# Projection in two pairs, copies of plain blocks in DRAM, and another order at the start of a layer

### Which function is being tuned?

```python
xn = layernorm(x)                                  # x: 16 x 2048 x 1024, f32
q, k, v = split(xn @ Wqkv.T + bqkv)                # 16 heads of 64; attention over the 16 positions
attn = softmax(mask + q @ k.T / 8) @ v             # mask blocks by groups of 4 positions
a = attn @ Wproj.T + bproj                         # the projection: 1024 -> 1024
h = silu((xn @ w1.T) * w1_s) * ((xn @ w2.T) * w2_s)   # 1024 -> 4096, twice
h = gelu((h @ h1.T) * h1_s)                        # 4096 -> 4096
h = gelu((h @ h2.T) * h2_s)                        # 4096 -> 4096
out = x + a + (h @ w3.T) * w3_s                    # 4096 -> 1024
```

### Which lines change?

- The projection runs in pairs 8 and 9 of h1, eight chains in each. Its first weight unit goes through the ring; the other three are loaded right behind it into `wpj`, which lies in the room of the values `v`, once the last attention product is done. The residual rows are loaded and stored one at a time, not two by two.
- In the first pass SyncE stores only the four sums of a unit of w1 and w2. The three plain quarters are copied from `wts` to `wc` in DRAM, on GpSimd's queue, three copies with each of the 32 pairs of h1 and h2. The sums are made one unit earlier.
- At the start of each layer M7 runs between the last matmul of M1 and the last one of M2. For this the sums S3 and T3 are made earlier, and the slots of the weight sums are exchanged.
- In the last layer ScalarE copies the second transposed block of the next pass one step earlier.

```diff
 PBASE = (0, 16, 32)
 NPAIR = 36
 QUARTER = ("A11", "A21", "A12", "A22")
-PROJ_AT = (8, 9, 10, 11)
+PROJ_AT = (8, 9)
 VECN = {"bqkv": 24, "bproj": 8, "w1s": 32, "w2s": 32, "h1s": 32, "h2s": 32, "w3s": 8}
...
     out = []
     for g in range(PAIRS[L]):
         out += [("L", L, g, a) for a in QUARTER]
-        if L == 0 and g in PROJ_AT:
-            out.append(("pj", PROJ_AT.index(g)))
+        if L == 0 and g == PROJ_AT[0]:
+            out.append(("pj", 0))
     return out
...
     n = PAIRS[L]
     if g == 0:
-        return [(0, "M1"), (0, "M2"), (0, "M6"), (0, "M7"), (0, "M5"), (1, "M1"), (0, "M3"), (0, "M4")]
+        return [(0, "M1"), (0, "M7"), (0, "M2"), (0, "M6"), (0, "M5"), (1, "M1"), (0, "M3"), (0, "M4")]
...
 T_BASE = (0, 16, 36)
 NTS = 52
 T_AT = [{x: i + 1 + T_BASE[L] for i, x in enumerate(T_ORDER[L])} for L in range(3)]
-WS_AT = {"S1": 1, "S3": 2, "S2": 3, "S4": 4}
-WS_SLOT = {"S1": 3, "S2": 2, "S3": 0, "S4": 1}
+WS_AT = {"S3": 1, "S1": 2, "S2": 3, "S4": 4}
+WS_SLOT = {"S1": 3, "S2": 0, "S3": 2, "S4": 1}
 
...
     vtm = zt[K_][:, :].rearrange("p (g c) -> p g c", c=1024)
+    wpj = zt[K_][:, 0:6144].rearrange("p (u c) -> p u c", c=2048)
...
                     g.wait_ge(p_u2 if two else p_u1, 4 * (j + 1))
-                    g.wait_ge(sw[i % 4], 112 * (i // 4 + 1))
+                    g.wait_ge(d_wc, 4 * (i + 1))
                 elif kind == "c":
...
-                    g.wait_ge(p_pj, 16 * t + 4 * (i + 1))
+                    g.wait_ge(p_pj, 16 * t + 4)
...
+            def quarters(i):
+
+                j, w = divmod(i, 2)
+                for m, q in (("M1", 0), ("M2", 1), ("M4", 3)):
+                    n = BLOCK_AT[4 + j, w, m]
+                    g.dma_start(out=wc_d[n // 4, :, 512 * (n % 4):512 * (n % 4 + 1)],
+                                in_=wts[U_B + i, :, 512 * q:512 * (q + 1)]).then_inc(wq, 16)
+
             for n, (t, u) in enumerate(UNITS):
...
                 if t == 1 and u == ("c", 0):
                     for i in range(4):
-                        g.wait_ge(sw[i], 112 * 8)
+                        g.wait_ge(sw[i], 64 * 8)
+                    g.wait_ge(wq, 16 * 96)
                 g.dma_start(out=raw[:, n % NRAW, :], in_=source(u)).then_inc(wl[n % NRAW], 16)
+                if t == 0 and u[0] == "L" and u[1] < 2 and u[3] == "A22":
+                    quarters(16 * u[1] + u[2])
+                if u[0] == "pj":
+                    g.wait_ge(p_av, GBASE[t] + ngr(t))
+                    for i in range(3):
+                        g.dma_start(out=wpj[:, i, :], in_=wts[U_PJ + 1 + i, :, :]).then_inc(kl[i], 16)
                 if n == 1:
...
             def store_blocks(u):
                 j, w = divmod(u, 2)
                 s.wait_ge(d_wc, 4 * (u + 1))
-                sl = slot_of(0, ("b", u))
-                for m, src in (("M1", raw[:, sl, 0:512]), ("M2", raw[:, sl, 512:1024]),
-                               ("M4", raw[:, sl, 1536:2048]), ("M5", wsum[:, u % 4, 0:512]),
-                               ("M6", wsum[:, u % 4, 512:1024]), ("M7", wsum[:, u % 4, 1024:1536]),
-                               ("M3", wsum[:, u % 4, 1536:2048])):
+                for i, m in enumerate(("M5", "M6", "M7", "M3")):
                     n = BLOCK_AT[4 + j, w, m]
-                    s.dma_start(out=wc_d[n // 4, :, 512 * (n % 4):512 * (n % 4 + 1)], in_=src).then_inc(sw[u % 4], 16)
+                    s.dma_start(out=wc_d[n // 4, :, 512 * (n % 4):512 * (n % 4 + 1)],
+                                in_=wsum[:, u % 4, 512 * i:512 * (i + 1)]).then_inc(sw[u % 4], 16)
 
...
                 load_res(t, 1)
-                for oc in range(0, 8, 2):
+                for oc in range(8):
                     store_part(t, oc)
-                    store_part(t, oc + 1)
                     if oc < 6:
                         load_res(t, oc + 2)
-                        load_res(t, oc + 3)
...
 
-            def first_two(t, L):
+            def first_three(t, L):
 
                 w1 = weights(t, L, 0, "M1")
                 bank_free(t, L, 0, "M1")
...
                     pe.wait_ge(d_h0, 64 * t + 60)
                 else:
                     pe.wait_ge(a_g, g_at(t, L - 1, 14, "21"))
-                most = 15
-                chain(t, L, 0, "M1", w1, 0, most)
+                chain(t, L, 0, "M1", w1, 0, 15)
                 w2 = weights(t, L, 0, "M2")
                 bank_free(t, L, 0, "M2")
-                chain(t, L, 0, "M2", w2, 0, most)
-                if L == 0:
-                    pe.wait_ge(d_h0, 64 * t + 64)
-                else:
+                chain(t, L, 0, "M2", w2, 0, 15)
+                if L:
                     pe.wait_ge(a_g, g_at(t, L - 1, 15, "11"))
-                chain(t, L, 0, "M1", w1, most, 16).then_inc(p_m, 1)
+                elif t:
+                    pe.wait_ge(d_h0, h_at(t, 15, "11"))
+                else:
+                    pe.wait_ge(d_h0, 61)
+                chain(t, L, 0, "M1", w1, 15, 16).then_inc(p_m, 1)
+                product(t, L, 0, "M7")
                 if L:
                     pe.wait_ge(a_g, g_at(t, L - 1, 15, "21"))
-                chain(t, L, 0, "M2", w2, most, 16).then_inc(p_m, 1)
+                else:
+                    pe.wait_ge(d_h0, 64 * t + 64)
+                chain(t, L, 0, "M2", w2, 15, 16).then_inc(p_m, 1)
 
...
             def proj(t, n):
                 oc, h = divmod(n, 2)
                 Th = TOKS[t] // 2
-                u = ("pj", oc // 2)
-                if n % 4 == 0:
-                    pe.wait_ge(*loaded(t, u))
+                w = raw[:, slot_of(t, ("pj", 0)), :] if n < 4 else wpj[:, n // 4 - 1, :]
+                if n == 0:
+                    pe.wait_ge(*loaded(t, ("pj", 0)))
+                elif n % 4 == 0:
+                    pe.wait_ge(kl[n // 4 - 1], 16 * (t + 1))
                 if n == 0:
                     pe.wait_ge(d_ao, 2 * (GBASE[t] + ngr(t)))
                 if n >= 4:
                     pe.wait_ge(d_pj, 16 * t + n - 3)
                 for k in range(CH):
                     mm = pe.matmul(out=PS[:, 4 + n % 4, 0:Th],
...
-                            first_two(t, L)
+                            first_three(t, L)
                         for i, (p, m) in enumerate(order):
-                            if g == 0 and i < 2:
+                            if g == 0 and i < 3:
                                 continue
                             if L == 0:
-                                if i == (2 if g == 0 else 0) and g < ng:
+                                if i == (3 if g == 0 else 0) and g < ng:
                                     scores(t, g)
                                 if i == 3 and 1 <= g <= ng:
                                     attend(t, g - 1)
-                                if g in PROJ_AT and i in (1, 2, 4, 5):
-                                    proj(t, 4 * PROJ_AT.index(g) + (1, 2, 4, 5).index(i))
+                                if g in PROJ_AT and i:
+                                    proj(t, 8 * PROJ_AT.index(g) + i - 1)
+                                if g in PROJ_AT and i == 6:
+                                    proj(t, 8 * PROJ_AT.index(g) + 6)
                             product(t, L, p, m)
+                            if L == 0 and g in PROJ_AT and i == 6:
+                                proj(t, 8 * PROJ_AT.index(g) + 7)
                             if L == 2 and t + 1 < NT:
...
                 if u >= 4:
-                    v.wait_ge(sw[u % 4], 112 * (u // 4))
+                    v.wait_ge(sw[u % 4], 64 * (u // 4))
                 elif u == 0:
...
+                elif name == "S1":
                     v.wait_ge(*loaded(t, ("L", L, g, "A22")))
-                elif name == "S3":
-                    v.wait_ge(*loaded(t, ("L", L, g, "A11")))
                 elif name == "S2":
                     v.wait_ge(d_ws, 4 * q + WS_AT["S1"])
                 else:
                     v.wait_ge(*loaded(t, ("L", L, g, "A12")))
                     v.wait_ge(d_ws, 4 * q + WS_AT["S2"])
                 if L == 0 and g == 0:
-                    if t == 0 and name == "S1":
-                        for i in range(4):
-                            v.wait_ge(sw[i], 112 * 8)
-                    elif t and name == "S2":
-                        v.wait_ge(a_si, h_at(t, 15, "22"))
-                    elif t and name == "S3":
-                        v.wait_ge(a_si, h_at(t, 15, "21"))
+                    if t == 0:
+                        v.wait_ge(sw[WS_SLOT[name]], 64 * 8)
+                    elif name == "S3":
+                        v.wait_ge(d_h0, h_at(t, 15, "22"))
+                    elif name == "S2":
+                        v.wait_ge(d_h0, h_at(t, 15, "21"))
                 else:
                     pL, pg = (L, g - 1) if g else (L - 1, PAIRS[L - 1] - 1)
...
                 if L == 0:
-                    v.wait_ge(d_h0, 64 * t + 4 * hi)
```

(86 more changed lines are left out.)

### What did one profiled run look like?

One profiled execution on the slowest core, in us unless ns is written; L12 is line 12 of the kernel. 1 busy time (PEld: TensorE's weight loads), 2 busy tenths in 40 slices (PEclk: granted clock), 3 DMA queues, 4 the chain that ended last, 5 costly groups with the idle time before them and its releaser, 6 DMA issues.

```text
span 5009.6 us, 83281 instructions; the slowest of 8 cores (4990.1 to 5009.6 us)
## 1 busy us (share of the span) xinstructions
PE 4826.8 (96%) x29392; PEld 2692.5 (54%) x29392; DVE 2431.8 (49%) x3285; ACT 1414.1 (28%) x2451; POOL 565.4 (11%) x1074
## 2 busy tenths in 40 slices
PE   8889999999999999999999999999999999989999
PEld 4445556555545555555555555555555555545555
DVE  5455343556734335567343355673433556734334
ACT  4122122155311221553112215531121254311121
POOL 1011011111000111111011111110011111101110
PEclk9999999999999999999999999999999999999999
DMA  8987666766565557665665575656655755555556
GB/s 167 207 152 127 128 110 118 155 158 185 103 127 116 109 108 154 156 182 98 131 120 108 102 163 153 179 102 130 119 102 113 166 152 173 102 135 106 112 107 135
DMA packets 212801, 672.41 MB, mean 134 GB/s; under 512 B 23856, under 2 KB 52656, under 8 KB 212400
## 3 DMA queue, kind: packets, MB, share of 16 engines
q0 software_dynamic: 152320, 553.72, 54.5%
q1 hardware_dynamic: 59936, 113.27, 8.4%
q10 hardware_dynamic: 144, 0.09, 0.0%
HBM read 1040.27 MB, written 62.91 MB: 220 GB/s over the span
## 4 chain that ended last, share of the span: by engine, by line
PE 87%; DMA 5%; SPq 3%; issue 2%; DVE 2%; ACT 0%; DVEq 0%; POOL 0%; POOLq 0%; ACTq 0%
PE PS L637 64%; PE PS L555 16%; DMA raw<-wts 5%; SPq L403 3%; PE PS L726 3%; PE PS L484 2%; DVE wsum L926 1%; PE PS L582 1%; DMA wc<-wsum 0%; PE PS L466 0%; PE PS L708 0%; DVE zD L946 0%; PE PS L688 0%; DVE zA L946 0%; POOL raw L351 0%
## 5 line engine op out<-in xcount | busy, mean ns | idle before, releaser
L351 POOL DMA_DIRECT2D raw<-wts x832 | 441.8, 534 | 3847.1 <-PE PS L637 3183.3
L961 DVE TENSOR_TENSOR Vb<-PS,Vb 128x416 f32<-128x416 f32 (+1 forms) x180 | 105.3, 585 | 1236.0 <-ACT Vb L1403 1210.4
L926 DVE TENSOR_TENSOR wsum<-raw 128x2048 bf16<-128x2048 bf16 x360 | 424.1, 1219 | 84.0 <-DMA raw<-wts 65.3
L555 PE MATMUL PS<-zG,raw 128*128 128x416 bf16 (+1 forms) x2208 | 421.7, 339 | 0.0
L555 PE MATMUL PS<-zJ,raw 128*128 128x416 bf16 (+1 forms) x1856 | 365.6, 339 | 0.3 <-ACT zK L1288 0.2
L1403 ACT ACTIVATE Vb<-PS 128x416 f32<-128x416 f32 (+1 forms) x180 | 92.2, 512 | 893.5 <-PE PS L637 887.4
L555 PEld LDWEIGHTS PS<-zG,raw 128*128 128x128 bf16 x2208 | 216.1, 98 | 171.8
L637 PE MATMUL PS<-zA,wsum 128*128 128x416 bf16 (+1 forms) x1600 | 293.3, 336 | 6.8 <-DVE wsum L926 3.5
L637 PE MATMUL PS<-zD,wsum 128*128 128x416 bf16 (+1 forms) x1600 | 295.0, 338 | 3.1 <-DVE zH L946 3.0
L637 PE MATMUL PS<-zC,wsum 128*128 128x416 bf16 (+1 forms) x1600 | 293.4, 336 | 1.8 <-DVE Ub L968 1.4
L637 PE MATMUL PS<-zG,raw 128*128 128x416 bf16 (+1 forms) x1600 | 294.2, 336 | 0.0
(11 more groups left out here) (189 smaller groups left out, 7037.3 us busy)
## 6 DMA issues: line engine op xcount, KB each, us to landing
raw<-wts POOLq DMA_DIRECT2D x832, 512.0 KB, 8.9
raw<-wc POOLq DMA_DIRECT2D x224, 512.0 KB, 4.5
wc<-wsum SPq DMA_DIRECT2D x128, 128.0 KB, 9.2
wc<-raw SPq DMA_DIRECT2D x96, 128.0 KB, 8.0
zK<-x SPq DMA_DIRECT2D x24, 512.0 KB, 8.7
smb<-xf SPq DMA_DIRECT2D x16, 416.0 KB, 5.6
t<-xf SPq DMA_DIRECT2D x16, 416.0 KB, 5.3
part<-smb SPq DMA_DIRECT2D x16, 416.0 KB, 3.0
```

The source lines that it names most:

```text
L351: g.dma_start(out=raw[:, n % NRAW, :], in_=source(u)).then_inc(wl[n % NRAW], 16)
L555: mm = pe.matmul(out=PS[:, bank, 0:Th], lhsT=wt[:, k * P:(k + 1) * P], rhs=rhs, start=(m in OPENS and k == 0), stop=(k == 3), skip_group_c ...
L926: v.tensor_tensor(out=wsum[:, WS_SLOT[name], :], in0=a, in1=b, op=op).then_inc(d_ws, 1)
L961: v.tensor_tensor(out=Vb[:, 0:Th], in0=PS[:, 3, 0:Th], in1=Vb[:, 0:Th], op=ALU.add).then_inc(d_22, 1)
```

### How fast was the old version?

| | us |
|---|---|
| runs | 5366.0, 5789.5, 5023.7 |
| the profiled execution | 5011.1 (span of its slowest core 5009.6) |
| TensorE busy | 4826.8 (96%) |
| VectorE busy | 2431.8 (49%) |
| ScalarE busy | 1414.1 (28%) |
| GpSimd busy | 565.4 (11%) |
| spans of the eight cores | 4990.1 to 5009.6 |
| mean granted TensorE clock | 0.986 to 0.988 |

### What happened to the run time?

The kernel now needs 3.0% less time.

The ratio of the changed kernel to the kernel before is 0.9702, with a 95% interval of 0.966 to 0.9743: 3.0% faster. Its fastest run took 4870.2 us beside 5018.5 before. Four runs gave 4870.2, 4980.0, 5168.5 and 5685.2 us (median 5074.3; 5194.8 for four runs before), and a fifth, outside that median, 4872.2. In the long runs of either kernel the cores of one die, or of both, ran at a lower clock (mean 0.839 to 0.973 in the changed kernel, where the others had 0.996 to 0.998), and these runs are left out of the ratio and of what follows.

A forecast was written before the change was run, and what follows sets the result against it. TensorE, busy 4826.8 of 5009.6 us, was taken as the bound, leaving its idle 183 us plus clock loss to win. 5011 - 105 - 35 - 12 + 10 = 4869, say 4870 us, with 8 chances in 10 between 4800 and 4955.

The forecast's parts named there:

- The projection, 105 us: Attention projection in five passes: all 75.8 us of weight waits and most of 36 us of clock loss go, 105 us won.
- Costs against the change, 10 us: 96 DRAM copies in the weight loads' queue, and residual rows turning over twice as fast: 10 us lost.
- Fewer bytes in the first pass, 35 us: First pass, 160 to 320 us: 27% less loaded and stored per unit, so DMA no longer quite binds, 35 us won.
- M7 between the parts of M1 and M2, 12 us: Starts of layers: M7 there fills about half of the 21.7 us that TensorE waits for weight sums, 12 us won.
- The other side, 5115 us: Each copy delays weight loads 8.0 us; 32 pairs, each 8 us longer, cost some 256 us. Slower by over 2%: 0.04.

### Why was the prediction right or wrong?

The main cause of the gain is the projection. Before, three of its four weight units were loaded, in every pass, into a ring slot that came free at the last product of a pair, and were needed one product later; TensorE waited 75.8 us for them in 15 waits, and behind such a wait it ran at 1.2 GHz for a while (eight matmuls in 2.93 us in place of 1.41). With only the projection put back, passes 2 to 5 took 3974.8 us, against 3883.8 in the changed kernel and 3977.4 before: it is worth 91.0 of the 93.6 us won there. The first pass won another 42.3 us (means over the cores): 25 by the end of its first layer, which is computed directly (the direct layer) and now stores four blocks of a unit in place of seven, and 17 behind it.

- **The time.** The forecast was 4870 us, between 4800 and 4955. The median of the four runs, 5074.3 us, lies above that range, and this is the step that failed outright. The forecast started from 5011 us, the one traced execution of before, and its range counted only what the kernel itself does; that a run can be longer by hundreds of microseconds was put at nothing without a reason, although runs of before already stood at 5023.7, 5366.0 and 5789.5 us. Of the four runs of the changed kernel three were of that kind (4980.0, 5168.5 and 5685.2 us). Its fastest, 4870.2 us, and the ratio of 0.9702 are close to the forecast (4870 / 5011 = 0.972).
- **The projection, 105 us.** Right in cause and near in size. In passes 2 to 5 it brought 91.0 us, where four fifths of 105 are 84. In the first pass it brought less than the 23 us of a later one: 12.8 counted from the end of the direct layer, 3.9 counted by the end of the pass, since the direct layer, which the projection does not touch, was 8 us longer in the one traced execution of the changed kernel. The waits for weights there (18.1 us before) gave way to 19 us of others around the projection, on VectorE's way through the residual rows and on one late unit.
- **Costs against the change, 10 us for the copies and the residual rows together.** The copies alone took that much. With seven stores and no copies the first pass was 10.5 us shorter behind the direct layer, and TensorE waited 12.8 us there and not 26.0. What the rows cost is inside the first-pass figure of the projection.
- **Fewer bytes in the first pass, 35 us.** Near in size. The direct layer went from 205.0 to 179.4 us (170 to 173 in three other kernels that compute it in the same way), and took 209.4 us with the seven stores back. That the gain comes from the bytes, as the forecast had it, and not from ring slots that come free earlier, is not separated; the DMA share did not fall (1.05 before, 1.07 after, between 160 and 240 us).
- **M7 between the parts of M1 and M2, 12 us.** Wrong. The waits for weight sums fell from 21.7 to 5.7 us, but with M7 back in its old place, and the sums still made earlier, they were also down, at 10.3. And a wait opened that the forecast had not looked for: M7 had also filled the time in which ScalarE clears the bank of M6 for M5. That came to about 0.9 us each, 13.7 us in 15 waits. With M7 put back, passes 2 to 5 took 3883.8 us, the same to a tenth of a microsecond. All parts but the projection together brought 2.6 us there. In the first pass, behind the direct layer, 15 us remain when the projection and the copies are accounted for (17.4 - 12.8 + 10.5); at the start of h1 TensorE had waited 9.5 us for a load and 5.8 for a weight sum. Slots that come free earlier, earlier sums and M7 all act there, and only M7 was taken back alone: 2.8 us more.
- **The other side, 5115 us, if each copy holds up the loads behind it for 8.0 us.** It did not happen. A copy took even longer to land, 13.3 us, but the 96 copies cost 10.5 us in all, so copies and loads overlapped. The forecast's own numbers did not give its 8 us per pair either: 24 us of copies in a pair of 19 leave 5, or 160 us in 32 pairs.

By the means over the cores the sum was 136 us against 142: about 104 for the projection (105 forecast), 25 for the direct layer (35), 18 for all that is left (12, for M7 alone), less 10.5 for the copies (10). That the fastest run fell on the forecast to within a microsecond is luck, since the parts missed in both directions.

Open: why VectorE waits for residual rows mostly in the first pass (36.8 us there, 5.6 in the second). Without copies it is still 30.3 us, so they are not the whole cause. With the copies in place and the projection in four pairs it never waited for them, so eight chains in a pair are needed for this wait. Larger buffers for these rows were not tried.

### What carries over to other kernels?

In a ring of buffers, ask for each unit which instruction frees its slot and how many instructions later it is needed: here one product of 2.8 us stood between, against a load of 7 us, and the DMA engines had had room before. A unit needed only now and then belongs in room that some other stage has finished with, not in the ring. Before a filler is moved into one gap, ask what it fills where it stands: M7 closed one wait and opened another of the same size. Transfers moved from a full stage to one with slack are paid back in part, so price the second stage too. And when runs of one kernel differ by more than the change is worth, say in the forecast which of them it is for.

### What was not expected of the hardware?

- Nearly a third of what the short waits cost was clock. Three waits of 5 us took 16 us of a pass, but the pass got about 23 us shorter (91.0 / 4); the granted clock was 0.91 over each of two 40 us stretches, and eight matmuls after a wait took 2.93 us in place of 1.41.
- A copy of 128 KB from DRAM to DRAM with a change of type, in GpSimd's queue beside weight loads, took 13.3 us to land (median of 96), longer than a load of 512 KB (8.9 us, and 10.1 between 330 and 960 us, where most of the copies are). The Trainium skill, in "DMA: Bandwidth & Descriptors", section "Issuing engines are not separate DMA queues", says that transfers of all issuing engines run and interleave on the same 16 DMA engines. The traces agree: the rows of 384 KB that SyncE loads in the first pass took 9.6 and 9.7 us to land with the copies in GpSimd's queue, and 5.4 and 7.5 without (medians of four). VectorE's waits for them fell less, from 36.8 to 30.3 us.
- A DMA share of 1.07 did not stop TensorE: it was busy for all 80 us from 160 to 240 us. The share alone does not say that a stage is bound by its transfers; the row of waits does.
